# A decoder block's attention loop: the order of its two score passes on TensorE, and a lead of eight units in place of nine

**Trace summary.** The page is one execution under the profiler, slowest core; times in us unless marked ns, Lnnn a source line. Parts: engine busy times, 40 slices in busy tenths (PEclk is TensorE's granted clock), DMA queues, the critical chain, the costliest instruction groups (busy, mean ns, idle before and its releaser), DMA issues.

```text
span 219.6 us, 5107 instructions
## 1 busy us (share of the span) xinstructions
PE 194.6 (89%) x1812; PEld 152.9 (70%) x1812; DVE 155.4 (71%) x457; ACT 104.4 (48%) x228; POOL 97.3 (44%) x149
## 2 busy tenths in 40 slices
PE   0589447977999999999999979999999999999993
PEld 0489345755777677767666646687888889888893
DVE  6788966666888787888898865565755645555554
ACT  7344533356676567666646655442227332222320
POOL 7552361659222212755656675155443344433300
PEclk9999955799999999999999985699999999999999
DMA  5717768764288776757755472000000001000001
GB/s 163 196 56 156 136 177 134 146 145 75 90 147 152 155 152 99 153 118 139 150 84 145 148 222 71 0 0 1 3 0 0 3 0 48 0 3 0 0 1 48
DMA packets 39210, 19.31 MB, mean 88 GB/s; under 512 B 26682, under 2 KB 38914, under 8 KB 39186
## 3 DMA queue, kind: packets, MB, share of 16 engines
q1 hardware_dynamic: 37826, 17.03, 36.9%
q10 hardware_dynamic: 1360, 1.97, 3.0%
HBM read 11.35 MB, written 6.82 MB: 83 GB/s over the span
## 4 chain that ended last, share of the span: by engine, by line
PE 63%; DVE 9%; POOL 3%; issue 2%; ACT 1%; DVEq 0%
PE bank_r L467 12%; PE bank_r L425 7%; PE bank_a L388 5%; PE bank_b L405 5%; PE bank_b L453 4%; PE bank_b L455 3%; PE bank_b L454 3%; PE bank_a L454 3%; PE bank_a L455 3%; PE bank_a L453 3%; PE bank_m L535 3%; PE bank_a L392 2%; PE bank_m L508 2%; PE bank_n L554 2%; DVE neg_max L770 1%
## 5 line engine op out<-in xcount | busy, mean ns | idle before, releaser
L770 DVE TENSOR_REDUCE neg_max<-bank_a 128x4 f32<-128x512 f32 x64 | 43.0, 676 | 2.8 <-PE bank_a L388 2.8
L697 ACT ACTIVATE probs<-bank_b 128x512 f32<-128x512 f32 x64 | 37.7, 598 | 12.7 <-PE bank_b L405 12.2
L467 PEld LDWEIGHTS bank_r<-w_sb,hid 128*128 128x128 f32 x256 | 30.7, 192 | 1.2
L467 PE MATMUL bank_r<-w_sb,hid 128*128 128x128 f32 x256 | 31.1, 275 | 0.0
L388 PE MATMUL bank_a<-k_rows,q_rows 96*128 96x128 bf16 x256 | 26.0, 231 | 4.8 <-DMA k_rows<-scratch 4.8
L425 PE MATMUL bank_r<-probs,v_aug 128*32 128x128 f32 x512 | 28.8, 299 | 0.0
L645 ACT ACTIVATE silu_sb<-bank_a 128x512 f32<-128x512 f32 x16 | 9.6, 598 | 36.0 <-PE bank_a L455 36.0
L405 PE MATMUL bank_b<-q_rows,k_rows 96*128 96x128 bf16 x256 | 26.5, 229 | 0.0
L1088 POOL TENSOR_SCALAR_AFFINE_SELECT probs<-probs 128x512 f32<-128x512 f32 x32 | 20.7, 657 | 12.8 <-ACT probs L697 12.6
L388 PEld LDWEIGHTS bank_a<-k_rows,q_rows 96*128 96x128 bf16 x256 | 17.9, 103 | 9.6 <-DMA k_rows<-scratch 5.2
L405 PEld LDWEIGHTS bank_b<-q_rows,k_rows 96*128 96x128 bf16 x256 | 19.9, 103 | 4.7 <-issue 0.6
(11 more groups left out here) (146 smaller groups left out, 402.2 us busy)
## 6 DMA issues: line engine op xcount, KB each, us to landing
q_rows<-scratch SPq DMA_DIRECT2D x16, 192.0 KB, 3.9
k_rows<-scratch SPq DMA_DIRECT2D x16, 192.0 KB, 4.6
scratch<-parts_x SPq DMA_DIRECT2D x8, 384.0 KB, 4.2
w_sb<-in_L_ffn_w_dram SPq DMA_DIRECT2D x12, 256.0 KB, 3.6
scratch<-parts ACTq DMA_DIRECT2D x5, 384.0 KB, 3.7
scratch<-parts SPq DMA_DIRECT2D x3, 384.0 KB, 3.9
q_rows<-fresh_rows SPq DMA_DIRECT2D x8, 72.0 KB
ctx_sb<-in_ctx_dram SPq DMA_DIRECT2D x1, 512.0 KB, 4.6
```

What stands on the lines that cost most here:

```text
L467: mm = pe.matmul(bank_r[k % 2][:, bb * P:(bb + 1) * P], hid[:, k % 2, c, bb * P:(bb + 1) * P], w2_sb[:, k % NE, c, :], start=(c == 0), sto ...
L697: act.activation(probs[:, u % PR, :], bank_b[u % 2][:, :], ACT.Exp, scale=SCALE)\
L770: dve.tensor_reduce(neg_max[:, n % 2, g * GH:(g + 1) * GH], bank_a[u % 2][:, :].rearrange("p (h k) -> p h k", h=GH), AX.X, ALU.max, negate ...
```

**Timings so far.**

- median of 3 runs: 220.52 us (220.31 to 221.2)
- the profiled execution: 221.65 us, span 219.6 us
- TensorE matmuls busy: 194.6 us (89%)
- VectorE busy: 155.4 us (71%)
- ScalarE / GpSimd busy: 104.4 us (48%) / 97.3 us (44%)
- chain that ended last, TensorE's share: 63%

**Reference program.**

```python
x = x + _L0_attn_ref(_layernorm(x), w_qkv, w_proj, b_proj)
x = x + _L0_xattn_ref(_layernorm(x), ctx, ctx, mask, Wq, Wk, Wv, Wo)
x = x + _L0_ffn_ref(_layernorm(x), w_gate, w1, w3, w2)
# attention, for each head:
scores = einsum('bhqd,bhkd->bhqk', q, k) * scale   # causal in the second one
out = einsum('bhqk,bhkd->bhqd', softmax(scores, axis=-1), v)
```

**Change tried.** In the loop on TensorE, pass b of a unit is issued ahead of the pass a that shares its place in the loop. Pass a is now that of the unit eight ahead, so the start issues passes a of units 0 to 7, and unit 8's comes behind pass b of unit 0. VectorE's maximum of unit 8 moves from its start into the loop, since it uses the same constant.

```diff
-LEAD_UNITS = 9
+LEAD_UNITS = 8
...
                 for g in range(NU):
                     u = n * NU + g
+                    if 0 <= u < UNITS:
+                        scores_b(u)
                     if 0 <= u + LEAD_UNITS < UNITS:
                         scores_a(u + LEAD_UNITS)
-                    if 0 <= u < UNITS:
-                        scores_b(u)
                     if 0 <= u - LAG < UNITS:
                         product_v(u - LAG)
...
             split_max(1)
-            maximum(8)
 
             for n in range(FIRST, TAIL):
```

**Effect.** Run time went up by 0.58%.

| | before | after |
|---|---|---|
| median of seven runs | 220.52 us (219.34 to 221.2) | 221.74 us (220.89 to 222.08) |
| ratio, 95% interval | | 1.0058 [1.003, 1.0085] |
| the profiled execution | 221.65 us, span 219.6 us | 222.02 us, span 220.0 us |
| mean granted clock of that execution | 0.945 | 0.938 |

The change makes the kernel slower by about 0.6%. The two profiled executions are only 0.4 us apart, since that of before, 221.65 us, was slower than all seven runs in the table; those seven spread over 1.9 us, which is more than the difference to explain. A kernel's median is over all its runs; ratios and counts leave out the few runs that took over 1.5% more than the fastest of the same kernel.

A forecast was written before the change was run, and what follows sets the result against it. The prediction took TensorE to bound the loop, with room on VectorE. Its terms, minus 0.5 and minus 0.2 us at the start and plus 0.3 at the loop's end, gave 0.4 us gained: 220.1 us, range 218.5 to 221.6.

The forecast's parts named there:

- The start: Start of the loop on TensorE: one pass a less ahead of every later place, about 0.5 us gained.
- Another 0.2 us: Start of the loop: pass b of unit 0 partly hides in TensorE's wait for step 2's rows, 0.2 us gained.
- The steady loop: TensorE's loop, busy without a gap from 57 to 103 us: no instruction removed, pace kept, no change in time.
- The rival: Shorter lead brings maxima late; their transposes wait some 0.2 us in each of 14 steps: 223 us; slower overall had chance 0.20.
- The sum at full clock: Whole kernel: minus 0.5, minus 0.2, plus 0.3, or 0.4 us gained, so 220.1 us.
- the 0.3 us counted at the end: End of the loop: the put-off pass a, about 0.4 us, is paid partly in TensorE's gaps, so plus 0.3 us.
- the half-clock stretch at 129 to 137 us: Late stretch at granted clock 0.59: shifted gaps ahead could shorten or lengthen it by a microsecond or two, most of the range.

The follow-up runs named there:

- The second set: The changed kernel run again without further edit, beside the kernel before on the same chip: 221.61 us against 220.94 us, ratio 1.0019 [0.9984, 1.0053].

**Why the prediction was wrong.**

The forecast was 220.1 us (218.5 to 221.6), a gain of 0.4 us within half a per cent; measured were 221.74 us, outside the range and on the other side.

**Main cause.** The new order lets TensorE run more of the loop at half clock. With three of TensorE's idle gaps, in steps 2 and 14 of the loop, filled by throwaway transposes, the kernel before took 218.71 us and the changed one 218.57 us; without the fill they took 220.52 and 221.74 us. What made the loss vanish was work that nobody needs: it only kept TensorE busy, and the granted clock was then 1.00 from 44 us to the end of the loop. Against their filled counterparts, three unfilled traces with pass b first (two of the changed kernel, one with the new order alone) lost 3.6 us each between steps 2 and 17, at half clock in steps 2 and 15; two traces of the kernel before lost 3.2 and 2.1 us, each at half clock in one of these places. In the changed kernel's first trace the granted clock was 0.55 from 50 to 57 us, 1.00 there in that of before, and the step across it took 9.06 us in place of 7.07. The order did it and not the lead: alone, pass b ahead of pass a took 222.09 us beside 220.94 us, the lead of eight 219.99 us beside 220.33 us, each beside the kernel before in its own set of runs.

**The start: right in size, for half the reason.** One pass a fewer ahead of the loop was to bring every later place forward by 0.5 us at half clock. In the first pair of traces the projection of step 2 came 0.53 us earlier; that pair alone shows little, since a second trace of the kernel before reached it as early as the changed one (48.83 against 48.82 us), its rows having come 0.44 us sooner. Counted from the end of the wait, step 2 came after 14.34 and 14.36 us in the changed kernel, 14.33 with the lead of eight alone, 14.86 and 14.78 in the kernel before and 14.77 with the order alone: a gain of 0.4 to 0.5 us, the lead's. Another 0.2 us was counted for pass b of unit 0, which might hide in the wait for the rows. It did not: it waited 3.95 us for the shift itself and began at 34.48 us, where pass a of unit 8 had begun at 34.49 us.

**The steady loop: right up to step 9, wrong in step 11.** From 57 to 103 us TensorE stays busy without a gap worth the name (20.00 of 20 us, then 25.93 of 26). But the loop as a whole was to keep its pace, and from step 2 to step 17, in the filled traces at full clock, it took 94.92 us after the change, 94.61 us with the order alone and 94.37 us before. Step 11 accounts for it: 7.32 and 7.09 us against 6.73.

**The rival: real in one step.** That the shorter lead would hold up the transposes of the maxima by 0.2 us in each of 14 steps, for 223 us, did not come. One transpose, in step 11, waits 0.6 us, for the copy of the logits, which stands behind the maximum and its split in VectorE's program. The order alone has that wait too (0.4 us), so it is mostly the order's.

**The sum at full clock: not borne out.** The sum was a gain of 0.4 us: 0.5 and 0.2 at the start, less 0.3 at the end of the loop. By the traces the start gained 0.4 to 0.5 us and the loop lost 0.55 us, so nothing is left of the gain; the medians of the two filled kernels, 0.14 us apart, can't tell its sign. Of the 0.3 us counted at the end, 0.14 is seen, in step 13, which now has one pass a more (5.62 us against 5.48 in the filled traces). With the lead of eight alone the kernel took 0.34 us less than the kernel before (ratio 0.9976 [0.9947, 1.0005]), which is near the forecast: the sum fits the half of the change for which it was made.

**The step that failed.** The prediction treated the half-clock stretch at 129 to 137 us as the only one, and a shift of it as a doubt that was as likely to help as to hurt. It looked for a half clock only where the one trace of before had one. The gap of 1.27 us ahead of step 2's projection was there in that trace as well, at full clock; in a second trace of the same program the clock fell behind it, to 0.57 from 50 to 57 us. One trace shows one draw; how often the clock falls at each place is a term of the sum. The prediction put the change of this term at nothing; it came to about 1 us (3.6 us lost at half clock in each trace with pass b first, 3.2 and 2.1 us in those of the kernel before). The new order's cost at full clock, also put at nothing, is the smaller second miss: 0.4 to 0.6 us in step 11, about what the start gained.

**What stays open.** Why the order makes a fall likelier isn't shown: the gap ahead of step 2's projection is 1.26 us after and 1.27 us before. Nor is it shown which of the gaps matters, since the fills that told were put into three at once. That a fall is likelier at all rests on a few traces, on the mean clocks and on the times: 25 of 28 runs with pass b first had a mean of 0.946 or less, against 30 of 66 of the kernel before. The one trace with the lead of eight alone also fell in both places, in the second only briefly (step 15 took 6.72 us, against 8.04 to 8.13 with pass b first). Mean clock explains only a part of the time: by the runs of before, whose medians are 221.0 us at 0.944 to 0.946 and 220.2 us at 0.953, the difference of the mean clocks (0.9447 against 0.9497) is worth an estimated 0.5 us, (0.0050 / 0.008) times 0.8; the measured loss was 1.2 us in one set of runs and 0.7 us in another. At the same mean clock, 0.943 to 0.946, the changed kernel still took 221.6 us against 221.0 us. Which stretch is slow may account for it, since the mean doesn't tell that, or the wait in step 11; no run separates them. The second set alone (1.0019 [0.9984, 1.0053]) would not have shown a loss.

**What to carry to other kernels.**

Where TensorE sits idle between busy stretches, as here for 1.2 to 1.3 us, count a fall of its clock as a risk there even if the trace in hand shows none, and take a second trace or the mean clock of many runs before pricing a change of half a per cent. To tell whether a small loss is a clock effect, fill the idle gaps in both versions with throwaway work: what remains is close to the change itself. Compare milestones from the end of a DMA wait, not from the start of the trace: here the rows came 0.44 us apart in two traces of the same program. Here the fill was also worth 1.9 us to the kernel before (220.61 us beside it) and an estimated 3.2 us to the changed one (221.74 less 218.57, from two sets of runs), more than the reordering ever was.

**What the runs showed of the hardware.**

The same program, with the same idle gap of 1.27 us, kept TensorE's clock at 1.00 (of 2.4 GHz) behind the gap in one execution and had it at half (1.2 GHz) in another; the mean clock of 66 runs of one kernel lay between 0.938 and 0.960, and their medians differed by 1.6 us between the runs at 0.944 to 0.946 and those at 0.959 or more. The Trainium skill's page "TensorE: Matmul & The Clock Gate", in its Part 1 on the clock gate, says that the gate judges TensorE's activity in windows that run freely and do not start with the kernel. The traces agree as far as they go, since a gap's outcome changed without a change in the program; no run here set the position of such a window, so that this is the reason isn't shown. The step across such a stretch took 2.0 us longer (9.06 against 7.07 us).
